# Zero matmuls in front of TensorE's waits in a four-layer transformer kernel

## The diff under test

A bf16 tile of zeros is made. `times_zero` multiplies zeros by zeros into a PSUM slot that the following item will overwrite; `fill_e` and `fill_r` wait for the slot after the last one and do this without taking it. The four zero matmuls at the start become 14 in bf16, on the small tile.

```diff
+        zeros = sb("zeros", [P, 1, P], BF16)
...
-            for _ in range(4):
-                pe.matmul(pvb[:, :], blank[:, 0:P], blank, start=True, stop=True)
+            def times_zero(ps, n):
+                for _ in range(n):
+                    pe.matmul(ps.rearrange("p (k n) -> p k n", k=HALF // P), zeros[:, 0, :],
+                              zeros[:, :, :].to_broadcast([P, HALF // P, P]), start=True, stop=True)
+            times_zero(pvb[:, :], 14)
...
+            def fill_e(n):
+                if e_used > 1:
+                    pe.wait_ge(e_free, e_used - 1)
+                times_zero(pair[e_used % 2][:, 0, :], n)
+            def fill_r(n):
+                if r_used > 2:
+                    pe.wait_ge(r_free, r_used - 2)
+                times_zero(bank[r_used % 3][:, :], n)
... last_half_out (end of a causal attention)
+                fill_e(8 if s == LAST_ATT else 3)
                 pe.wait_ge(r_free, r_used)
                 transpose_half(A, half)
...
+                fill_e(3)
                 pe.wait_ge(e_free, e_used)
                 project_out(s, half, w)
... attention: "s"
+                        ps = e_slot()
+                        if kind_before in ("b", "s"):
+                            times_zero(ps[:, 0, :], 3)
                         pe.wait_ge(low_ready, n + 1)
... attention: last "pv" and last "accT" of the last stage
+                            fill_e(1)
                         pe.wait_ge(e_free, max(e_at[g, qh, kb], e_after(s, ("v", kb // 2))))
...
+                            times_zero(ps[:, :], 2)
                         pe.wait_ge(acc_ready, n + 1)
... windowed: first "q", ahead of the units, each "uT", each "pv", "xout"
+                        fill_r(4)
                     pe.wait_ge(acc_ready, ACC0[s] + n_pv)
...
+                fill_e(4)
                 pe.wait_ge(cast_ready, 2)
...
+                        ps = r_slot()
+                        times_zero(ps[:, :], 8 if k == len(UNITS) - 2 else 1)
                         pe.wait_ge(u_ready, k + 1)
...
+                        fill_r(3)
                         pe.wait_ge(acc_ready, ACC0[s] + n)
...
+                        fill_r(4)
                         pe.wait_ge(xn_ready, xn_at(s, 0))
... short_ffn, at (half, fc) == (1, X_AT) of the gated layer
+                            fill_e(8)
                             new_x(s, halves_out(s)[0])
```

More of the change, by code:

```diff
@@ L864, in attention @@
                             next(between, None)
-            pool.memset(nms_r[:, :, :, :].bitcast(F32), 0.0).then_inc(warm, 1)
+            pool.memset(zeros[:, :, :], 0.0).then_inc(warm, 1)
+            pool.memset(nms_r[:, :, :, :].bitcast(F32), 0.0)
             blank_v(1)
@@ L1598, in _ @@
             pe.wait_ge(warm, 1)
-            blank = nms_r[:, 0, :, :].rearrange("p t n -> p (t n)").bitcast(F32)
-            for _ in range(4):
-                pe.matmul(pvb[:, :], blank[:, 0:P], blank, start=True, stop=True)
+            def times_zero(ps, n):
[3 more added lines that the diff above has]
+            times_zero(pvb[:, :], 14)
             def r_slot():
@@ L1667, in attention @@
                 pe.wait_ge(*{0: (ld_x, 16 * 2), 4: (ld_att2, 16), 6: (ld_att3, 16)}[s])
+                kind_now = None
                 for item in PLANS[s]:
+                    kind_before, kind_now = kind_now, item[0]
                     if item == ("weights", 1):
@@ L1699, in attention @@
                             pe.wait_ge(picks_ready, 1)
-                        ps = e_slot()
                         for k in range(2):
@@ L1767, in attention @@
                             pe.wait_ge(acc_ready, n_acc)
+                        if (g, qh) == STAGES[-1] and kb == TH * (qh + 1) - 1:
+                            fill_e(1)
                         pe.wait_ge(e_free, max(e_at[g, qh, kb], e_after(s, ("v", kb // 2))))
@@ L1778, in attention @@
                         n = ACC0[s] + STAGES.index((g, qh))
+                        ps = r_slot()
+                        if (g, qh) == STAGES[-1]:
+                            times_zero(ps[:, :], 2)
                         pe.wait_ge(acc_ready, n + 1)
-                        ps = r_slot()
                         for tt_ in range(TH):
@@ L1872, in q_rows @@
                         pe.wait_ge(row_free, n)
+                    else:
+                        fill_r(4)
                     pe.wait_ge(acc_ready, ACC0[s] + n_pv)
```

## What the kernel has to compute

```python
x = _layernorm(x + causal_attention_0(x));  x = _layernorm(x + gated_ffn_int8(x))
x = _layernorm(x + local_attention(x));     x = _layernorm(x + mixture_of_8_experts(x))
x = _layernorm(x + causal_attention_2(x));  x = _layernorm(x + binarized_linear(x))
x = _layernorm(x + causal_attention_3(x));  x = _layernorm(x + ternary_ffn(x))
# local: window of 64, two softmaxes per head
diff = relu(p1 - lam * p2);  out = diff / (diff.sum(-1) + 1e-6) @ v
```

## The kernel as it stood

| quantity | before |
|---|---|
| median of three runs | 1083.48 us (1082.8 to 1086.67) |
| the profiled execution: its own time, its span | 1087.31 us, 1085.5 us |
| mean granted TensorE clock | 0.927 |
| TensorE busy | 979.3 us, 90% |
| VectorE busy | 699.9 us, 64% |
| ScalarE busy | 531.8 us, 49% |
| GpSimd busy | 334.8 us, 31% |

### One profiled run, no edit

How to read it: one execution, slowest core, us unless ns; L and a number is a source line. 1 busy time by engine, 2 the same in 40 slices (tenths; PEclk the granted TensorE clock), 3 DMA queues, 4 the chain that set the end, 5 groups by cost and what they waited for, 6 DMA issues and landing times. The chain is left out here.

```text
span 1085.5 us, 16666 instructions
## 1 busy us (share of the span) xinstructions
PE 979.3 (90%) x5922; PEld 562.4 (52%) x5922; DVE 699.9 (64%) x1987; ACT 531.8 (49%) x1140; POOL 334.8 (31%) x464
## 2 busy tenths in 40 slices
PE   8999999889998888999999999999888988889796
PEld 3544454676444554433486544445545544445575
DVE  1667774677696976453223567777761777877587
ACT  4566666344788861121102556665343535565442
POOL 3211112243487861000002121112110246662442
PEclk8989999889798979999999889999888968999899
DMA  6000000100001200210000020000000000000001
GB/s 247 1 2 1 2 2 1 54 1 3 6 20 45 91 1 1 82 63 1 0 1 1 1 117 2 1 1 2 1 0 1 1 1 2 1 1 1 1 2 39
DMA packets 4821, 21.61 MB, mean 20 GB/s; under 512 B 489, under 2 KB 1769, under 8 KB 3844
## 3 DMA queue, kind: packets, MB, share of 16 engines
q1 hardware_dynamic: 4740, 20.55, 5.0%
HBM read 19.01 MB, written 1.05 MB: 18 GB/s over the span
## 5 line engine op out<-in xcount | busy, mean ns | idle before, releaser
L993 ACT ACTIVATE PB<-pair 128x1024 f32<-128x1024 f32 (+3 forms) x288 | 223.3, 811 | 140.5 <-PE pair L1756 139.4
L1253 DVE CUSTOM_DVE_ANT_0 junk<-bank,cst 128x128 bf16<-128x128 f32 (+3 forms) x384 | 171.0, 488 | 109.7 <-PE bank L1740 107.2
L825 POOL TENSOR_SCALAR_AFFINE_SELECT PB<-PB 128x256 f32<-128x256 f32 x192 | 79.2, 416 | 311.5 <-ACT PB L993 309.1
L1256 DVE TENSOR_REDUCE pmx<-bank 128x1 f32<-128x512 f32 x192 | 122.6, 685 | 51.9 <-PE bank L1740 51.1
L1740 PE MATMUL bank<-KO_r,QO_r 64*128 64x512 f32 (+3 forms) x576 | 142.9, 423 | 10.8 <-DVE A L1331 5.0
L1772 PE MATMUL pvb<-PB,V 128*32 128x512 f32 (+3 forms) x1152 | 125.2, 506 | 11.8 <-ACT PB L993 8.4
L1740 PEld LDWEIGHTS bank<-KO_r,QO_r 64*128 64x128 f32 x576 | 74.2, 193 | 111.5 <-DVE pmx L1253 40.4
L1752 PE MATMUL pair<-QO_r,KO_r 64*128 64x512 f32 (+3 forms) x576 | 115.9, 393 | 11.8 <-ACT PB L993 10.6
L831 POOL TENSOR_TENSOR parts_r<-y_f,parts_r 128x512 fp32r<-128x512 f32 x24 | 30.6, 1275 | 294.4 <-ACT parts_r L964 294.4
L1756 PE MATMUL pair<-ms,sel_r 64*128 64x512 f32 (+3 forms) x576 | 102.3, 347 | 0.0
L1064 ACT ACTIVATE KO<-pair,nm 128x128 f32<-128x128 f32 x256 | 90.3, 393 | 15.1 <-DVE nm L1476 15.0
(11 more groups left out here) (232 smaller groups left out, 1694.9 us busy)
## 6 DMA issues: line engine op xcount, KB each, us to landing
WF<-in_moe_gu SPq DMA_DIRECT2D x1, 3520.0 KB, 12.5
WF<-in_tern_w SPq DMA_DIRECT2D x1, 3072.0 KB, 10.1
WA<-in_w_att SPq DMA_DIRECT2D x2, 1024.0 KB, 11.2
V<-in_moe_d SPq DMA_DIRECT2D x1, 1792.0 KB, 7.6
xT<-in_xT SPq DMA_DIRECT2D x2, 512.0 KB, 5.9
WA<-in_w_att SPq DMA_DIRECT2D x2, 512.0 KB, 7.8
X<-in_x SPq DMA_DIRECT2D x1, 1024.0 KB, 10.6
A<-in_rope SPq DMA_DIRECT2D x1, 1024.0 KB, 4.9
```

Source lines behind the costliest of these rows:

```text
L825: pool.affine_select(p2, p2, pattern=[[0, 2], [1, P]], compare_op=ALU.is_ge, fill=0.0, base=0, channel_multiplier=-1).then_inc(causal, 1)
L993: act.activation(pb[:, st % 2, 2 * i:2 * i + 2, 0:n], ps[:, :, 0:n], ACT.Exp, scale=scale)\
L1253: r_done(dve.tensor_tensor_reduce(junk[:, (r_used - 1) % 3, 0:n], ps[:, 0:n], tri[:, HALF - n:HALF], 1.0, LOWEST, ALU.add, ALU.max, accum_ ...
L1256: r_done(dve.tensor_reduce(to, ps[:, 0:n], AX.X, ALU.max))
```

## Timing with the edit

The edit saved 2.9% of the run time.

The change takes the kernel from 1084.18 us to 1053.12 us, medians of four runs each: a ratio of 0.971, with a 95% interval of 0.969 to 0.973, so 31.1 us less. The profiled execution took 1051.1 us with a span of 1049.4 us. Its mean granted clock is 0.984; in the profiled execution of the kernel before it was 0.927. Within the span of the kernel before, 158.0 us are recorded at 0.5: the levels and the low time of the prediction are those of its trace.

A forecast was written before the change was run, and what follows sets the result against it. TensorE, busiest at 90% of the span, was taken to set the pace at half speed in the low-clock stretches. 1083.5 us minus 23 for the clock plus 7 for exposed zeros gave about 1067 us, range 1047 to 1081.

The forecast's parts named there:

- the low time of the prediction: Whole kernel before: about 158 us of TensorE at the lower clock level, from a mean granted clock of 0.927.
- The clock is what the zeros buy: In front of waits: zero matmuls remove no work but keep TensorE from resting; the clock behind the wait may come back.
- The reach of the zeros: Low time where zeros stand: 41 us local attention, 29 causal attention ends and gated layer, 19 operand builds; 89 us.
- Half of the low time, and half of that again: Of 89 us low time, full clock gives back 44 us at most; about half of that, 23 us, expected.
- the prediction's reason that other engines also set the pace: Local attention: VectorE, ScalarE and GpSimd are busy for much of it, one reason for expecting 23 of 44 us.
- The price: Zeros in local and causal attentions: most fall into waits, 7 us left on the path.
- Its bound for zeros that are all exposed: Some 75 zeros in the local attention, up to 176 in three causal ones: 16 and 39 us, all exposed.
- Zeros shorter than their wait: Some fills are shorter than the wait they precede: four zeros 0.9 us, wait 2.05 us; one reason for 23 us.
- The other side: Behind long waits the clock falls anyway; zeros delay ready chains, losing some 10 us, 1093 us; slower given 0.10.

## Afterwards

### Why the prediction was right, and short by half

The forecast was 1067 us, within 1047 to 1081 us; measured were 1053.12 us. The direction, the mechanism and the range held; the gain was 31 us where 16 were forecast.

**The clock is what the zeros buy: right, and shown.** The main cause of the gain is that TensorE's clock stays up behind waits: its mean went from 0.927 to 0.984. With every zero and every moved wait in place but only 8 columns in each zero, the kernel took 1087.5 us beside 1087.9 us for the kernel before, at clocks of 0.923 to 0.935. With 512 columns the time is 31 us less. In the stretches between the same VectorE instructions (every twelfth taken as a cut) that had the upper clock in both traces and no zeros, 650 us in all, the two kernels differ by 0.1 us in sum, and by less than 1 us where the cuts are set at other instructions: nothing else changed.

**The reach of the zeros: the step that was mis-sized.** The prediction counted 89 us of time at the lower clock "where the zeros stand": 41 us in the local attention, 48 us at the ends of the causal attentions, in the gated layer and at operand builds. By the mean granted clock, low time went from 158 us ((1 - 0.927) x 2 x 1085.5) to 34 us ((1 - 0.984) x 2 x 1049.4); the clock records have 158.0 and 33.0 us: 125 us fewer. In the local attention 37.5 us went, close to the count. Outside it some 87 us went in place of 48, by the clock records of the two traces: 26 us in the second causal attention, 22 us in the binarized layer with the operand builds behind it (67.6 us at 0.84 before, 59.5 us at 1.00 after, the stage with the largest gain for its length), 17 us in each of the other two attentions, 7 us in the gated layer and 2 us in the last layer, while the mixture got 3 us more. The prediction does not list its stretches, so which of them it left out stays open.

**Half of the low time, and half of that again: about right.** The prediction took half of the low time as the most that full clock could give, and about half of that as what would come, 23 of 44 us. Four projection matmuls of the local attention took 3.48 us at a clock of 0.50 (from 272.49 us, before) and 1.98 us at 1.00 (from 268.80 us, after), not quite twice as long. By the levels of 1 and 0.5, all of 125 us could have been worth an estimated 62 us; 31 came, with the price of the zeros taken off, so some 34 to 43 us before it by the estimate below. In the local attention 37.5 us less low time gave 11.4 us. VectorE is busy for 123, ScalarE for 112 and GpSimd for 102 of its 142 us, which fits the prediction's reason that other engines also set the pace; no run tests that reason alone. Leaving out the zeros of the local attention and the mixture cost the local attention all of its gain (153.9 us).

**The price: 7 us, compatible with what the runs show.** The prediction left 7 us of zeros on the path. In stretches with the upper clock in both traces, 52 to 65 zeros (the number hangs on where the cuts lie) cost 1 to 4 us, 0.02 to 0.07 us each; taken over 175 zeros, an estimate of 3 to 12 us. Its bound for zeros that are all exposed was too high: it counted up to 176 in the causal attentions, and the trace has 175 behind the start in the whole kernel, 75 of them in the local attention and the mixture. They are cheap because most of them lie in waits: the operand matmuls' waits fell from 13.4 to 3.3 us. The waits are nearly full with that. Twice the zeros took the saving from 31.1 to 12.0 us, 0.11 us for each further zero, at the same clock (0.983).

**Zeros shorter than their wait: wrong as an objection.** The prediction held part of the gain back because some zeros are too few for their wait: four of 0.9 us in all in front of a wait of 2.05 us. They left 1.07 us idle, and the clock behind it was 1.00, where it had been 0.62 in the kernel before.

**The other side, clock down all the same and zeros in the way, 1093 us:** did not come as a whole, but both halves of it happened in places. Zeros in the way: eight zeros at the start of the mixture could write only when VectorE had freed their slot, at the end of the wait, and then stood behind it for 3.43 us; that place is 2.3 us longer than before. Clock down all the same: in the gated layer the same eight zeros in front of the same waits kept the clock up with the whole change, and not in the trace of the run without the later zeros of the local attention and the mixture (45.2 us at 1.00, 48.1 us at 0.93). The mixture's other 1.7 us, of 4.0 us, come from a fall of the clock where there are no zeros; in seven traces it fell there in four. Why it falls in one execution and not in another stays open.

### What to carry to other kernels

Look at the granted clock by stage before the busy shares: a TensorE that is 88% busy at 0.84 has work that is simply slow. Short waits in front of small work are where zeros into a slot that is about to be overwritten paid here, and they need not cover the whole wait. See that the slot is free before the wait: zeros that must wait for their slot stand behind the wait and delay the work (2.3 us here). Fill up to the wait's length and no further: beyond it each zero costs real time (0.11 us here). And count all stretches that the zeros reach, also those behind the ones that you had in mind.

### What the runs showed of the hardware

Matmuls of zeros among the other work kept TensorE's clock at the upper of its two recorded levels (1 and 0.5), in one place across a wait that stayed half empty (1.07 of 2.05 us). They made time at the lower clock rarer (34 us, 158 us before) and did not rule it out: behind the same zeros and waits of 1.10 and 1.30 us the clock fell in one execution and held in another. The same number of zero instructions with 8 columns, each with its weight load, did not keep it up: 0.923 to 0.935. At the end of the first causal attention the 16 projection matmuls took 3.62 us behind the zeros and 5.62 us without them. For the first 6 us of the kernel after, the profile gives a clock of 1.00, but the first clock record stands at 6.1 us, and the 14 zeros that start there took 634 ns each in the median, those in the rest of the kernel 379 ns.

```profile
L1604 PE MATMUL pvb<-zeros x14: 379/634/634, 1.1 to 6.3; 128*128 128x512 bf16 x14
```

The savings are local: the zeros of the local attention and the mixture alone saved 6.6 us, the others alone 23.6 us, together 30.2 of 31.1 us.
